# Graph attention on one core: x split four tiles ahead, r finished a step later, G of pair two sooner, statistics on VectorE

### What does this kernel compute?

```python
q = x @ W_q.T + b_q
k = x @ W_k.T + b_k
v = x @ W_v.T + b_v
z = (q @ k.T) / sqrt(512) * adj
z = where(z == 0, -10000, z)
out = relu(softmax(z, axis=1) @ v)
y = x + out
return (y - mean(y)) / sqrt(var(y) + 1e-5)      # over each row
```

### Which lines change?

1. Two more slots for tiles of x (eight instead of six), and high and low halves made four tiles ahead of V instead of three.
2. In step c of the preparing stage ScalarE finishes r of tile c, not of tile c + 1.
3. The columns of b_k and b_q are loaded by SyncE's queue behind W_q instead of ScalarE's queue at the start.
4. In the first pair, G of the next pair is made two steps earlier (TensorE, ScalarE, VectorE).
5. The row statistics are made by bn_stats and bn_aggr on VectorE instead of a sum on VectorE and a square on ScalarE; the normalisation is one step earlier, the store two steps earlier, and the last tile's second piece is stored by ScalarE's queue.
6. The loops of VectorE and GpSimd over tiles are written out.

```diff
-        x_slot += [probs[1][:, KD * D + D * i:KD * D + D * (i + 1)] for i in range(2)]
+        x_slot += [probs[1][:, KD * D + D * i:KD * D + D * (i + 1)] for i in range(3)]
+        x_slot += [probs[0][:, KD * D + KD * D // 2:KD * D + KD * D // 2 + D]]
...
-        BY_DMA, AHEAD = 4, 3
+        BY_DMA, AHEAD = 4, 4
...
+        def first_pair(p):
+            return isinstance(p, int) and p == 0
+        def g_step(p):
+            return G_STEP - 2 if first_pair(p) else G_STEP
+        def g_even_step(p):
+            return G_EVEN_STEP - 2 if first_pair(p) else G_EVEN_STEP
...
# SyncE
                 sp.dma_start(wq_in[:, m, :], w_q[m * P:(m + 1) * P, :]).then_inc(wq_loaded[m], 16)
+            sp.dma_start(bk_cols[:, :], b_k.rearrange(columns, p=P), allow_slow_non_contiguous=True
+                         ).then_inc(biases_loaded, 16)
+            sp.dma_start(bq_cols[:, :], b_q.rearrange(columns, p=P), allow_slow_non_contiguous=True
+                         ).then_inc(biases_loaded, 16)
             load_chunk(2)
             load_chunk(3)
...
-                if exists(t) and b == 3:
+                if exists(t) and b == 1:
                     store(t, odd)
...
# GpSimd
-            with pool.Fori(0, TILES) as t:
+            for t in range(TILES):
...
# ScalarE
-            act.dma_start(bk_cols[:, :], b_k.rearrange(columns, p=P), allow_slow_non_contiguous=True
-                          ).then_inc(biases_loaded, 16)
-            act.dma_start(bq_cols[:, :], b_q.rearrange(columns, p=P), allow_slow_non_contiguous=True
-                          ).then_inc(biases_loaded, 16)
...
-            for c in range(2):
-                finish_r(c)
-                load_chunk(c + SLOTS)
             take_v(2)
-            for c in range(2, 4):
+            high_x(6)
+            for c in range(3):
                 finish_r(c)
                 load_chunk(c + SLOTS)
             for c in range(3, TILES - 2):
                 take_v(c)
                 if c + AHEAD < TILES:
                     high_x(c + AHEAD)
-                finish_r(c + 1)
-                if c + 1 + SLOTS < TILES:
-                    load_chunk(c + 1 + SLOTS)
+                finish_r(c)
+                if c + SLOTS < TILES:
+                    load_chunk(c + SLOTS)
...
-                if exists(t) and b == 1:
-                    square(t, odd)
-                if j == G_EVEN_STEP and not (isinstance(p, int) and p + 1 >= PAIRS):
+                if j == g_even_step(p) and not (isinstance(p, int) and p + 1 >= PAIRS):
                     take_g(p + 1, 0)
...
+            act.wait_ge(y_ready, TILES)
+            for first, rows in pieces(TILES - 1)[1:]:
+                act.dma_start(out[(TILES - 1) * P + first:(TILES - 1) * P + first + rows, :],
+                              y[1][first:first + rows, :]).then_inc(end_stored, 16)
...
# VectorE
             take_v(2)
+            low_x(6)
...
-                                               op0=ALU.max, op1=ALU.add, accum_out=row_sum[:, :]).then_inc(resid_added, 1)
+                                               op0=ALU.max, op1=ALU.add).then_inc(resid_added, 1)
                 dve.wait_ge(resid_added, t + 1)
-                nc.vector.tensor_scalar(minus_mean[:, :], row_sum[:, :], -1.0 / D, None, ALU.mult
-                                        ).then_inc(mean_ready, 1)
+                nc.vector.bn_stats(row_stats[:, :], y[odd][:, :]).then_inc(stats_ready, 1)
+                dve.wait_ge(stats_ready, t + 1)
+                nc.vector.bn_aggr(mean_var[:, :], row_stats[:, :]).then_inc(mean_ready, 1)
+                dve.wait_ge(mean_ready, t + 1)
+                nc.vector.tensor_scalar(var_eps[:, :], mean_var[:, 1:2], EPS, None, ALU.add).then_inc(var_ready, 1)
...
-                if exists(t) and b == 2:
+                if exists(t) and b == 1:
                     normalise(t, odd)
...
# TensorE
-                if j == G_STEP and not (isinstance(p, int) and p + 1 >= PAIRS):
+                if j == g_step(p) and not (isinstance(p, int) and p + 1 >= PAIRS):
                     g_columns(p + 1)
```

More of the change, by code:

```diff
@@ L109, in graph_attention_kernel @@
         inverse = [sbuf(f"inverse{i}", [P, 1], f32) for i in range(2)]
[L110 to L113, removed]
+        row_stats = sbuf("row_stats", [P, 6], f32)
+        mean_var = sbuf("mean_var", [P, 2], f32)
         var_eps = sbuf("var_eps", [P, 1], f32)
@@ L145, in graph_attention_kernel @@
         assert all(SCORE_BANK[j] != SCORE_BANK[(j + d) % STEPS] for j in range(STEPS) for d in range(1, RUN_AHEAD))
-        deviations = c_rows
         w_bank = bank[0:2] + g_bank
@@ L177, in graph_attention_kernel @@
             "sums_taken", "total_ready", "inverse_ready", "out_taken", "resid_added"))
-        mean_ready, squares_ready, var_ready, rstd_ready, y_ready = (sem(n) for n in (
-            "mean_ready", "squares_ready", "var_ready", "rstd_ready", "y_ready"))
+        stats_ready, mean_ready, var_ready, rstd_ready, y_ready, end_stored = (sem(n) for n in (
+            "stats_ready", "mean_ready", "var_ready", "rstd_ready", "y_ready", "end_stored"))
         A_ORDER = [*range(1, KD), 0]
@@ L252, in _ @@
                 sp.dma_start(wq_in[:, m, :], w_q[m * P:(m + 1) * P, :]).then_inc(wq_loaded[m], 16)
+            columns = "(k p) -> p k"
+            sp.dma_start(bk_cols[:, :], b_k.rearrange(columns, p=P), allow_slow_non_contiguous=True
+                         ).then_inc(biases_loaded, 16)
+            sp.dma_start(bq_cols[:, :], b_q.rearrange(columns, p=P), allow_slow_non_contiguous=True
+                         ).then_inc(biases_loaded, 16)
             load_chunk(2)
@@ L283, in store @@
                 wait(sp, y_ready, t + 1)
-                for first, rows in pieces(t):
+                for first, rows in pieces(t)[:1]:
                     sp.dma_start(out[bass.ds(t * P + first, rows), :], y[odd][first:first + rows, :]
@@ L319, in _ @@
                     sp_step(p, j)
+            sp.wait_ge(end_stored, 16)
             for odd in range(2):
-                sp.wait_ge(stored[odd], ALL_Y[odd])
+                sp.wait_ge(stored[odd], 16 * PAIRS)
         @block.gpsimd
@@ L327, in _ @@
             nc.gpsimd.memset(minus_half[:, :], -0.5).then_inc(identity_ready, 1)
-            nc.gpsimd.memset(eps[:, :], EPS).then_inc(identity_ready, 1)
-            pool.wait_ge(identity_ready, 3)
+            pool.wait_ge(identity_ready, 2)
             nc.gpsimd.affine_select(out=identity[:, :], in_=identity[:, :], compare_op=ALU.not_equal, fill=1.0,
                                     base=0, pattern=[[-1, P]], channel_multiplier=1).then_inc(identity_ready, 1)
-            with pool.Fori(0, TILES) as t:
+            for t in range(TILES):
                 pool.wait_ge(var_ready, t + 1)
@@ L380, in take_c @@
                 act.wait_ge(c_ready, 2)
-            columns = "(k p) -> p k"
-            act.dma_start(bk_cols[:, :], b_k.rearrange(columns, p=P), allow_slow_non_contiguous=True
-                          ).then_inc(biases_loaded, 16)
-            act.dma_start(bq_cols[:, :], b_q.rearrange(columns, p=P), allow_slow_non_contiguous=True
-                          ).then_inc(biases_loaded, 16)
             take_transposed_x(0)
@@ L463, in high_halves @@
                 copy(stage_of(odd, b)[:, 0, 0:width[b]], probs[odd][:, b * BLK:b * BLK + width[b]]).then_inc(p_high, 1)
[L465 to L473, removed]
+            for c in range(TILES - 2, TILES):
+                finish_r(c)
             take_v(TILES - 2)
@@ L490, in act_step @@
                     scale_adj(t, odd, b)
-                t, odd, b = tile_of(p, j, LAG_N)
-                if exists(t) and b == 1:
-                    square(t, odd)
-                if j == G_EVEN_STEP and not (isinstance(p, int) and p + 1 >= PAIRS):
+                if j == g_even_step(p) and not (isinstance(p, int) and p + 1 >= PAIRS):
                     take_g(p + 1, 0)
@@ L657, in finish_tile @@
                 nc.vector.scalar_tensor_tensor(out=y[odd][:, :], in0=y[odd][:, :], scalar=0.0, in1=x_in[odd][:, :],
-                                               op0=ALU.max, op1=ALU.add, accum_out=row_sum[:, :]).then_inc(resid_added, 1)
+                                               op0=ALU.max, op1=ALU.add).then_inc(resid_added, 1)
                 dve.wait_ge(resid_added, t + 1)
-                nc.vector.tensor_scalar(minus_mean[:, :], row_sum[:, :], -1.0 / D, None, ALU.mult
-                                        ).then_inc(mean_ready, 1)
+                nc.vector.bn_stats(row_stats[:, :], y[odd][:, :]).then_inc(stats_ready, 1)
[3 more added lines that the diff above has]
+                nc.vector.tensor_scalar(var_eps[:, :], mean_var[:, 1:2], EPS, None, ALU.add).then_inc(var_ready, 1)
             def normalise(t, odd):
                 dve.wait_ge(rstd_ready, t + 1)
-                nc.vector.tensor_scalar(y[odd][:, :], y[odd][:, :], minus_mean[:, :], rstd[:, :], ALU.add,
```

(6 more changed lines are left out.)

### Where does the old version spend its time?

The page is one execution under the profiler, slowest core; times in us unless marked ns, Lnnn a source line. Parts: engine busy times, 40 slices in busy tenths (PEclk is TensorE's granted clock), DMA queues, the critical chain, the costliest instruction groups (busy, mean ns, idle before and its releaser), DMA issues.

```text
span 1061.4 us, 14793 instructions
## 1 busy us (share of the span) xinstructions
PE 1035.3 (98%) x5240; PEld 514.2 (48%) x5240; DVE 603.6 (57%) x1146; ACT 444.2 (42%) x1034; POOL 15.1 (1%) x34
## 2 busy tenths in 40 slices
PE   8779999999999999999999999999999999999997
PEld 4334554454544544544545445445455454454443
DVE  5665675555556466556464655664655646645651
ACT  4443364443453254244434532542445345325430
POOL 0000000000000000000000000000000000000000
PEclk9999999999999999999999999999999999999999
DMA  7774253544444344335443452544344534526251
GB/s 247 145 156 123 88 128 102 133 110 90 116 109 131 64 132 119 99 94 133 109 104 94 109 138 59 131 116 121 77 130 107 127 71 109 138 62 136 45 124 45
DMA packets 220100, 118.58 MB, mean 112 GB/s; under 512 B 205100, under 2 KB 205100, under 8 KB 216745
## 3 DMA queue, kind: packets, MB, share of 16 engines
q1 hardware_dynamic: 216122, 112.99, 43.8%
q10 hardware_dynamic: 3950, 5.25, 1.6%
HBM read 61.32 MB, written 6.81 MB: 64 GB/s over the span
## 4 chain that ended last, share of the span: by engine, by line
issue 99%; POOL 0%; POOLq 0%; DVE 0%
POOL rstd L334 0%; POOLq L332 0%; POOLq L334 0%; DVE y L665 0%; POOL identity L326 0%; POOL identity L330 0%; POOLq L330 0%; POOL eps L328 0%; POOL minus_half L327 0%; POOLq L849 0%
## 5 line engine op out<-in xcount | busy, mean ns | idle before, releaser
L611 DVE SCALAR_TENSOR_TENSOR probs<-bank,r_all,adj_t 128x512 f32<-128x512 f32 (+1 forms) x182 | 129.6, 712 | 366.0 <-PE bank L714 365.9
L712 PE MATMUL bank<-xT,G 128*128 128x512 f16 (+1 forms) x728 | 264.9, 364 | 2.1 <-DVE G L600 2.1
L714 PE MATMUL bank<-xT,G 128*128 128x512 f16 (+1 forms) x728 | 264.8, 364 | 0.0
L713 PE MATMUL bank<-xT,G 128*128 128x512 f16 (+1 forms) x728 | 264.8, 364 | 0.0
L712 PE MATMUL bank<-V,pT 128*128 128x512 f16 x676 | 256.2, 379 | 0.0
L713 PE MATMUL bank<-V,pT 128*128 128x512 f16 x676 | 256.2, 379 | 0.0
L714 PE MATMUL bank<-V,pT 128*128 128x512 f16 x676 | 256.2, 379 | 0.0
L455 ACT ACTIVATE probs<-probs,exp_bias 128x512 f32<-128x512 f32 (+1 forms) x182 | 123.3, 678 | 287.7 <-DVE exp_bias L628 287.7
L340 ACT ACTIVATE stage<-probs 128x512 f16<-128x512 f32 x164 | 103.2, 629 | 80.3 <-DMA pT<-stage 72.0
L615 DVE SCALAR_TENSOR_TENSOR probs<-probs 128x512 f32<-128x512 f32 (+1 forms) x182 | 119.0, 654 | 6.3
L622 DVE TENSOR_REDUCE mins<-probs 128x1 f32<-128x512 f32 (+1 forms) x182 | 116.5, 640 | 0.3
(11 more groups left out here) (89 smaller groups left out, 641.1 us busy)
## 6 DMA issues: line engine op xcount, KB each, us to landing
adj_t<-in_adj_dram SPq DMA_DIRECT2D x25, 1663.5 KB, 7.2
x_in<-in_x_dram SPq DMA_DIRECT2D x27, 256.0 KB, 2.8
out_dram<-y SPq DMA_DIRECT2D x25, 256.0 KB, 2.4
pT<-stage SPq DMA_TRANSPOSE x156, 3.1
x_in<-in_x_dram ACTq DMA_DIRECT2D x7, 256.0 KB, 3.4
pT<-in_x_dram ACTq DMA_DIRECT2D x6, 256.0 KB, 3.5
probs<-in_x_dram ACTq DMA_DIRECT2D x6, 256.0 KB, 3.5
adj_t<-in_adj_dram SPq DMA_DIRECT2D x1, 1455.6 KB, 8.3
```

What stands on the lines that cost most here:

```text
L611: nc.vector.scalar_tensor_tensor(out=u, in0=score_bank[SCORE_BANK[BLOCKS * odd + b]][:, 0:w], scalar=r_all[:, bass.ds(t, 1)], in1=adj_t[od ...
L712: nc.tensor.matmul(dst, lhs[0], rhs[0], start=(j == 0), stop=False)
L713: nc.tensor.matmul(dst, lhs[0], rhs[1], start=False, stop=False)
L714: return nc.tensor.matmul(dst, lhs[1], rhs[0], start=False, stop=(j == n - 1))
```

### How long did it take before?

| | |
|---|---|
| median of 3 runs | 1063.43 us |
| profiled execution, its own time | 1063.23 us |
| its span | 1061.4 us |
| TensorE (PE) busy | 1035.3 us, 98% |
| VectorE (DVE) busy | 603.6 us, 57% |
| ScalarE (ACT) busy | 444.2 us, 42% |
| GpSimd (POOL) busy | 15.1 us, 1% |
| DMA moved | 118.58 MB, mean 112 GB/s |
| granted clock, mean | 0.997 |

### Did it help?

New time over old: 0.983, so faster.

The changed kernel takes 1045.36 us (median, 1045.04 to 1046.42) beside 1063.14 us of the kernel before in the same session: a ratio of 0.983, 95% interval 0.9813 to 0.9848, so 17.8 us less. The profiled execution took 1045.63 us, with a span of 1043.8 us against 1061.4 us.

What follows compares the result with a forecast made beforehand. TensorE was taken to bound the kernel, though not full in the V stage. 12 us there, 2.1 for G and 0.6 at the end sum to 14.7 us, from 1063.4 to 1048.7 us, range 1044 to 1055.5.

Steps and rivals of the forecast that it cites:

- G of pair two: First pair: making G two steps sooner removes TensorE's one wait for it, 2.1 us.
- The V stage: Stage making V: a tile could take 2.6 us, not 3.43; up to 16 us on some 20 tiles, 12 taken.
- a loop through ScalarE and VectorE: V stage: ScalarE copies, then idles 1.56 us until VectorE's low half and r's product; adding a step later ends that.
- One more tile ahead hides the latency: V stage: making halves of x one more tile ahead hides the transpose's latency; no size of its own.
- The end: Last tile: three ScalarE rows go, about 1 us of VectorE work comes, last store on its own queue; 0.6 us.
- The extra work on VectorE costs nothing: Tiles other than the last: the extra VectorE work lies beside a full TensorE and costs nothing.
- The bias columns: Loads of the bias columns: moving them is worth nothing or 0.5 us either way.
- The way to the slower side: DMA engines already set the pace, denser stage lowers the clock, later x loads delay the start: 1065 us; slower 0.02.

### Why was the prediction right?

It forecast 1048.7 us with a range of 1044 to 1055.5 us, and 1045.36 us was measured. The sum of 14.7 us was 3 us short: 2.25 us in the term for the stage that makes V, and 0.87 us at the start, for which the sum had no term.

**The main cause.** The stage that makes V was bound by its helpers: TensorE needs 2.59 us for a tile of x and got one about every 3.4 us. Two limits lay side by side, and the change removes both. The first is a loop: ScalarE waited 1.56 us per step for VectorE's product of the same step before it added r, and so came late with its next copies, 3.0 us a tile, or 3.64 us in steps with a piece of W_k or W_q. With r's addition put back into the same step alone the kernel took 1057.03 us instead of 1045.36 us, and TensorE waited 9.4 us for VectorE and never for a transpose. The second is a late start: high half, low half and transpose of a tile were begun three tiles ahead, behind the copy of V of the step. From the start of that copy to TensorE's use they took 6.3 us where it was read, and only two tiles of TensorE's work, 5.2 us, lay between. With three tiles ahead put back alone it took 1054.4 us. With both put back it took 1058.49 us; the kernel before with both changes and nothing else took 1049.61 us, a ratio of 0.9871. So this pair brings 13.8 of the 17.8 us, with what the clock has in it (below). The rest is G of pair two, the start and the end; the last store and the statistics had no run of their own, and their sizes are read from the traces.

**The V stage, 12 us forecast, 14.25 us measured.** This term was mis-sized, and that it came so close is in part luck. The rhythm was read correctly: 3.43 us a tile, and a loop through ScalarE and VectorE. 0.8 us on some 20 tiles, 16 us, was too much: from the first V product to that of the sixth tile the kernel before took 15.25 us and the changed one 15.40 us, so nothing was to be had there. The gain lies in the next 15 tiles, 53.88 us before and 40.76 us after, 13.1 us with the clock, and 0.8 us is a shorter wait, at the end of the stage, for what VectorE makes for G's bias. Then 4 us were taken off, because the DMA engines would be busy for 2.3 to 2.7 us of each 2.6 us tile and might set the pace. They were that busy, and didn't set it. From 40 to 60 us they stood at a share of 0.96 and moved 202 GB/s, and TensorE was busy for 20.00 of 20 us; the waits for transposed x that were left in the whole stage came to 1.4 us. They stand near 28 and 31 us, beside the highest share, 1.62 from 28 to 30 us, and no run shows whether the DMA load made them. A share near 1 did not mean here that transfers were late; the question is whether each lands before its use. The Trainium skill, "DMA: Bandwidth & Descriptors", section "Latency and other measured facts", gives 261 GB/s for transposing transfers with a non-contiguous middle dimension, measured on one kernel; the 202 GB/s here are a mix of transposes and plain loads, and no run here shows the rate of transposes alone.

Left out of the sum was the clock. Before, TensorE idled for 2.15 us near 28 us, and the granted clock then stood at 0.79, 0.50 and 0.86 in three windows of 2 us, which cost 1.7 us of the 14.25. After the change it stayed at 1.00. Without it the stage gained 12.55 us, close to the 12 only because too many tiles and a needless deduction offset each other. Why the clock fell there stays open: a wait of 2.06 us for G, later in the same execution, was not followed by a lower clock, nor was one of 2.12 us near 60 us in the kernel with halves three tiles ahead. The clock differs between executions of one kernel: the kernel before took 1061.64 us in one with a mean granted clock of 0.999 and 1068.83 us in one with 0.994. No run shows that the change keeps it from falling.

**One more tile ahead hides the latency.** Right, but it is the start that counts, not the number of tiles: with three tiles ahead and the halves of x made before V is taken in each step, the kernel took 1044.49 us (ratio 0.9821), not told apart from four ahead (0.983). All runs with r a step later had eight slots for x, so what the two more slots are worth is not shown. The Trainium skill, "DMA: Bandwidth & Descriptors", section "Rules for kernel authors", says to issue a DMA early and to wait for it late; that run agrees: with the halves, and so the transposes, issued earlier the waits for transposed x fell from 7.9 to 0.3 us.

**G of pair two, 2.1 us.** Right: the wait of 2.06 us is gone, and the stretch from the end of the V stage to the last matmul is 2.23 us shorter. The rest, about 0.2 us, is the overlap of two matmuls that a wait also breaks: the record of the last matmul ahead of the wait is 0.27 us long, and without a wait the next one starts after 0.11 us there.

**The end, 0.6 us forecast, 0.25 us measured.** ScalarE's square, read-out and variance, with hand-overs, took from 1055.28 us (the start of the residual's addition) to 1057.42 us (the start of the power on GpSimd), 2.14 us; bn_stats (0.69 us), bn_aggr (0.18 us) and an addition (0.15 us) make it 1.90 us. The last store on a queue of its own brought nothing: from the end of the normalisation to the end of the span it is 2.83 us before and 2.84 us after.

**The extra work on VectorE costs nothing.** Right: the statistics add 18.1 + 4.7 us, and TensorE is busy for 840.00 us of the 840 us from 180 to 1020 us in both kernels, before and after.

**The bias columns, nothing or 0.5 us either way.** Right in the result: put back at the start, the kernel took 1045.73 us. Inside, two effects cancel: the first tile of x is used 0.7 us later and the first V product starts at 10.26 instead of 9.45 us, but the waits for transposed x fall from 1.4 to 0.6 us and the V stage takes 65.31 instead of 66.87 us. So 0.81 of the 0.87 us at the start are this move's, and they are lost again in the V stage.

**The way to the slower side** (DMA engines as the pace, a lower clock, a later start) failed in each part: 2.59 us a tile was reached, the clock did not fall in the V stage, and the first V product started 0.87 us earlier.

### What carries over to other kernels?

When the busiest engine waits a little in every step, work out the period of each loop and chain beside it from start to start, before you believe the name on the wait: with the loop in place, going from three tiles ahead to four moved 10.7 us under the transposes to 9.4 us under VectorE's name, and the span fell only from 1055.5 to 1055.0 us. For a lookahead, count the work that lies between the start of the helper chain and its use, in order on the engines; n tiles ahead, started behind this tile's result, leave n - 1 tiles. Moving the start forward within the step was worth as much here as another tile ahead.

### What did the runs show of the hardware?

- In the changed kernel the DMA share stood near or above 1 for stretches (0.96 from 40 to 60 us, 1.22 from 20 to 30 us), and TensorE waited for transposed x for 1.4 us in the whole stage.
- A transpose of one x tile of 256 KB of halves inside the on-chip memory landed 3.0 to 6.9 us after its issue, median 4.4 us, beside loads of x; the denser stage moved neither the shortest nor the median (3.0 and 4.4 us before too). With halves three tiles ahead and r a step later the medians were lower, 3.4 us, and 3.7 us with the halves made before V; why is not shown.
- The granted clock fell to 0.50 in one window of 2 us after a wait of 2.15 us near 28 us, and did not after waits of nearly the same length elsewhere (2.06 us for G near 152 us; 2.12 us near 60 us with halves three tiles ahead), where it stayed at 1.00. No run isolates what set it off.
- bn_stats over 128 x 512 float32 took 695 ns, as long as one plain pass of VectorE over the same tile (692 ns); ScalarE's square with its read-out took 721 + 186 ns.
